# Output projection, norm and router logits of one batch entry placed inside the attention stage, behind the next entry's attention

## The edit

`attn_out` is gone, and `attend` has become `attend_out`. The numerators and sums of a group go from SBUF to SBUF. When an entry's four groups are done, VectorE inverts its sums; they go to DRAM and come back broadcast over the 16 rows of each head (`share`), in place of the matmul. The rest of the entry's output work is put at fixed steps `q` (0 to 15, group times 4 plus `c`) of the next entry, with one spare bank `pX`, each use of which waits for the reading of the one before. That bank comes from the column scores, which have two banks in place of three and signal each bank by itself. In layer 1 the two heads of a pair share one bank and one exponential for `c` of 2 and 3. The order of the column and row scores within a pair is changed, as the diff shows. Layer 1 holds 5 groups of inputs in place of 6. The last entry's output work follows the last group. The load of the expert weights `down`, which ran beside the output stage of layer 0, is issued behind that of `gate_up` as routing begins.

```diff
+    E = gate.shape[1]
+    NB = 5 if causal else 6
...
+    NUSE = 12 if causal else 16
+    USES = 5
...
-        pST = [m.ps(f"pST{u}", [P, T]) for u in range(3)]
+        num = [m.sb(f"num{w}", [P, DC, T]) for w in range(2)]
+        sums = [m.sb(f"sums{w}", [P, T // 8]) for w in range(2)]
+        share = m.sb("share", [P, DC, T])
+        oT = m.sb("oT", [P, DC, T])
+        xin = m.sb("x", [P, BT, D])
+        xT = m.sb("xT", [P, DC, T])
+        wsb = m.sb("wo", [P, DC, D])
+        gsb = m.sb("gate", [P, DC, E])
+        if bo is not None:
+            bsb = m.sb("bo", [P, D])
+        nm = Norm(m, 1)
+        pST = [m.ps(f"pST{u}", [P, T]) for u in range(2)]
         pS = [m.ps(f"pS{u}", [P, 2, T]) for u in range(2)]
         pO = m.ps("pO", [P, T])
...
+        pX = m.ps("pX", [P, T])
...
+        def use(i, c, j):
+            return i * NUSE + (c * G + j if not causal or c < 2 else 2 * G + (c - 2) * 2 + j // 2)
...
+        def bank(b, k):
+            return pX[:, :] if b < B - 1 else (pX[:, :], pST[0][:, :], pX[:, :], pST[1][:, :], pS[0][:, 0, :])[k]
...
-            def o_out(i):
+            def o_move(i):
+                g, b = i % NG, i // NG
+                half = (g % 2) * (P // 2)
+                if b > 1:
+                    sp.wait_ge(s_oT, (b - 1) * DC)
                 sp.wait_ge(s_o, i + 1)
-                sp.dma_start(o[i], osb[i % NG][:, :]).then_inc(s_os[i % NG], 16)
+                sp.dma_start(sums[b % 2][g * 2 * HD:(g + 1) * 2 * HD, :], osb[g][1:P:2 * HD, :]).then_inc(s_os[g], 16)
+                sp.dma_start(num[b % 2][half:half + P // 2, g // 2, :], osb[g][0:P:2, :]).then_inc(s_os[g], 16)
...
+            def x_load(b):
+                if b > 0:
+                    sp.wait_ge(s_pr, (b - 1) * USES + 2)
+                sp.dma_start(xin[:, :, :], x[b * T:(b + 1) * T, :].rearrange("(t p) d -> p t d", p=P)).then_inc(s_x, 16)
...
+            def inverses(b):
+                sp.wait_ge(s_rec, b + 1)
+                sp.dma_start(rd[b].rearrange("h (a t) -> (h a) t", a=8), sums[b % 2][:, :]).then_inc(s_rst, 16)
+                if b > 0:
+                    sp.wait_ge(s_oT, b * DC)
+                sp.wait_ge(s_rst, (b + 1) * 16)
+                for c in range(DC):
+                    sp.dma_start(share[:, c, :], rd[b, c * NH // DC:(c + 1) * NH // DC, :].rearrange("h (a t) -> h a t", a=1)
+                                 .broadcast_to((NH // DC, HD, T))).then_inc(s_rd, 16)
...
+            def x_store(b):
+                sp.wait_ge(nm.s_xn, b + 1)
+                sp.dma_start(x_out[b * T:(b + 1) * T, :].rearrange("(t p) d -> p t d", p=P), nm.xn[0][:, :, :]).then_inc(s_out, 16)
...
             for i in range(GROUPS):
+                b, s = i // NG - 1, i % NG
                 if i + 1 < GROUPS:
                     maxima_in(i + 1)
                 if i > 0:
-                    o_out(i - 1)
+                    o_move(i - 1)
+                if s == 1 and b >= 0:
+                    inverses(b)
                 if i + NB - 1 < GROUPS:
                     if i > 0:
                         sp.wait_ge(s_pv, i * KC)
                     load(i + NB - 1)
-            o_out(GROUPS - 1)
-            for g in range(NG):
-                sp.wait_ge(s_os[g], 16 * B)
+                if b >= 0 and s == 0:
+                    x_load(b)
+                    if b > 0:
+                        xT_store(b - 1)
+                if b >= 0 and s == 3:
+                    x_store(b)
+            o_move(GROUPS - 1)
+            inverses(B - 1)
...
+            def col_scores(i, c, p, u):
                 r = i % NB
-                n = i * NST + c * G + 2 * p
+                n = use(i, c, 2 * p + u)
+                both = causal and c >= 2
                 lo = c * P if causal else 0
-                for u in range(2):
-                    wait(pe, s_exp, n + u - 2)
-                    rows = slice(0, 2 * QKM) if causal else slice(u * P // 2, u * P // 2 + QKM)
-                    last = pe.matmul(pST[(n + u) % 3][:, lo:T], ks[r][rows, p, c * P:(c + 1) * P],
-                                     qs[r][rows, 2 * u + p if causal else p, lo:T], start=True, stop=True)
-                last.then_inc(s_st, 1)
+                cols = slice(u * (T - lo), (u + 1) * (T - lo)) if both else slice(lo, T)
+                if u == 0 or not both:
+                    wait(pe, s_exp, n - 1)
+                rows = slice(0, 2 * QKM) if causal else slice(u * P // 2, u * P // 2 + QKM)
+                last = pe.matmul(pST[n % 2][:, cols], ks[r][rows, p, c * P:(c + 1) * P],
+                                 qs[r][rows, 2 * u + p if causal else p, lo:T], start=True, stop=True)
+                if u == 1 or not both:
+                    last.then_inc(s_st, 1)
...
+            def output(b, h):
+                if h == 0:
+                    pe.wait_ge(s_oT, (b + 1) * DC)
+                if h == 0 or b < B - 1:
+                    wait(pe, s_pr, b * USES + h)
+                for t in range(2):
+                    for c in range(DC):
+                        last = pe.matmul(bank(b, h)[:, t * D:(t + 1) * D], oT[:, c, (2 * h + t) * P:(2 * h + t + 1) * P], wsb[:, c, :],
+                                         start=(c == 0), stop=(c == DC - 1))
+                last.then_inc(s_px, 1)
+            def turn(b, c):
+                if c == 0:
+                    pe.wait_ge(nm.s_xn, b + 1)
+                if b < B - 1:
+                    pe.wait_ge(s_pr, b * USES + 2 + c)
+                for t in range(BT):
+                    last = pe.transpose(bank(b, 2 + c)[:, t * P:(t + 1) * P], nm.xn[0][:, t, c * P:(c + 1) * P], ident[:, :])
+                last.then_inc(s_px, 1)
+            def router(b):
+                pe.wait_ge(s_pr, b * USES + 4)
+                for t in range(BT):
+                    for c in range(DC):
+                        last = pe.matmul(bank(b, 4)[:, t * E:(t + 1) * E], xT[:, c, t * P:(t + 1) * P], gsb[:, c, :],
+                                         start=(c == 0), stop=(c == DC - 1))
+                last.then_inc(s_px, 1)
...
+            def behind(i, c):
+                b, q = i // NG - 1, i % NG * KC + c
+                if b < 0:
+                    return
+                if q == 7:
+                    output(b, 0)
+                elif q == 9:
+                    output(b, 1)
+                elif q == 13:
+                    turn(b, 0)
+                elif q == 14:
+                    turn(b, 1)
+                elif q == 15:
+                    router(b)
...
                 for c in range(KC):
-                    col_scores(i, c, 0)
-                    if more:
-                        row_scores(i + 2, c, 0)
-                    if not causal:
-                        if c > 1:
-                            sums_before(i, c - 1)
-                        elif c == 0 and i > 0:
-                            sums_before(i - 1, KC - 1)
-                    col_scores(i, c, 1)
-                    if more:
-                        row_scores(i + 2, c, 1)
+                    for p in range(2):
+                        col_scores(i, c, p, 0)
+                        if causal and c >= 2:
+                            col_scores(i, c, p, 1)
+                        if more:
+                            out = row_bank(i + 2, c, p)
+                            if causal:
+                                for u in range(2):
+                                    row_mask(out, c, u)
+                            row_scores(out, i + 2, c, p, 1)
+                            if causal and c < 2:
+                                col_scores(i, c, p, 1)
+                            row_scores(out, i + 2, c, p, 0).then_inc(s_s, 1)
+                        elif causal and c < 2:
+                            col_scores(i, c, p, 1)
+                        if not causal:
+                            col_scores(i, c, p, 1)
+                        if p == 0 and not causal:
+                            if c > 1:
+                                sums_before(i, c - 1)
+                            elif c == 0 and i > 0:
+                                sums_before(i - 1, KC - 1)
                     if c > 0:
                         values(i, c - 1)
                     elif i > 0:
@@ -471,11 +671,17 @@
                             sums_above(i - 1)
                     if c == 0 and i + 1 < GROUPS:
                         turn_maxima(i + 1)
+                    behind(i, c)
...
+            for h in range(2):
+                output(B - 1, h)
+            for c in range(DC):
+                turn(B - 1, c)
+            router(B - 1)
...
+            def turned(b, c):
+                act.wait_ge(s_px, b * USES + 3 + c)
+                if xT_out is not None:
+                    wait(act, s_xTo, b * 16)
+                act.copy(xT[:, c, :], bank(b, 2 + c)).then_inc(s_pr, 1)
...
+                b, q = i // NG - 1, i % NG * KC + c
+                if b < 0:
+                    return
```

(301 more changed lines are left out.)

535 lines of the change are left out of this document (132 added, 403 removed).

## What the kernel has to compute

```python
attn = softmax(q @ k.T / sqrt(16))      # layer 0: softmax over all keys, then the upper triangle set to 0
                                        # layer 1: the upper triangle masked before the softmax
x = layernorm(x + (attn @ v) @ Wo + bo) # layer 1 has no bo
logits = x @ gate                       # 32 experts, best 4 per token (layer 0); 8 experts, best 2 in all (layer 1)
x = layernorm(x + experts(x, logits))
```

## Baseline

| what | value |
| --- | --- |
| time, median of 3 runs (lowest, highest) | 1218.05 us (1213.13, 1224.09) |
| the profiled execution, its time and its span | 1225.26 us, 1223.5 us |
| TensorE busy, with its granted clock over the span | 953.9 us (78%), 0.847 |
| VectorE, ScalarE, GpSimd busy | 626.5, 458.9, 441.7 us |
| maxima of the row scores, VectorE, 256 times | 257.3 us busy, 1024 ns each |
| exponentials, ScalarE, 512 times | 236.6 us busy, 514 ns each |
| `attended` stored by the attention stages | 32 times 256 KB, 2.1 us from issue to landing |
| `a_q` loaded from `q_parts` | 64 times 128 KB, 4.1 us from issue to landing |

### One profiled run, no edit

One profiled execution on the slowest core, in us unless ns is written; L12 is line 12 of the kernel. 1 busy time (PEld: TensorE's weight loads), 2 busy tenths in 40 slices (PEclk: granted clock), 3 DMA queues, 4 the chain that ended last, 5 costly groups with the idle time before them and its releaser, 6 DMA issues. The chain is left out here.

```text
span 1223.5 us, 17962 instructions
## 1 busy us (share of the span) xinstructions
PE 953.9 (78%) x5608; PEld 610.8 (50%) x5609; DVE 626.5 (51%) x1150; ACT 458.9 (38%) x1036; POOL 441.7 (36%) x676
## 2 busy tenths in 40 slices
PE   8739999995932588888705762999999695999996
PEld 4413333331721466666503331555554274899996
DVE  4556888851628544444324543565552263444444
ACT  2205878882001333333201110465665113544442
POOL 4813454553300356555377703123332014500000
PEclk9956999997855799999956785699997586999999
DMA  6876555305660144444544757755520527200000
GB/s 189 250 128 101 97 118 99 70 28 170 152 258 0 37 136 135 134 130 126 129 155 134 245 184 139 116 110 119 110 67 27 170 104 237 83 18 1 17 17 17
DMA packets 103666, 139.42 MB, mean 114 GB/s; under 512 B 27856, under 2 KB 67408, under 8 KB 103376
## 3 DMA queue, kind: packets, MB, share of 16 engines
q1 hardware_dynamic: 94944, 107.44, 34.4%
q0 software_dynamic: 7680, 20.98, 6.6%
q10 hardware_dynamic: 976, 10.16, 2.6%
HBM read 85.59 MB, written 52.43 MB: 113 GB/s over the span
## 5 line engine op out<-in xcount | busy, mean ns | idle before, releaser
L528 DVE TENSOR_REDUCE a_mx<-a_pS 128x2 f32<-128x1024 f32 (+3 forms) x256 | 257.3, 1024 | 113.9 <-PE a_pS L394 72.0
L505 ACT ACTIVATE a_pt<-a_pST 128x512 f32<-128x512 f32 (+3 forms) x512 | 236.6, 514 | 121.2 <-PE a_pST L413 116.4
L413 PE MATMUL a_pST<-a_q,a_k 50*128 50x512 f32 (+4 forms) x512 | 158.4, 450 | 10.8 <-ACT a_pt L505 10.1
L413 PEld LDWEIGHTS a_pST<-a_q,a_k 50*128 50x128 f32 (+1 forms) x512 | 77.8, 199 | 121.2 <-ACT a_pt L505 95.2
L585 POOL TENSOR_SCALAR_AFFINE_SELECT a_pt<-a_pt 128x512 f32<-128x512 f32 x128 | 81.3, 635 | 115.9 <-ACT a_pt L505 111.6
L1196 POOL DMA_INDIRECT e_xin<-x,e_cur x96 | 94.0, 979 | 75.7 <-POOL e_cur L1193 55.2
L418 PE MATMUL a_pO<-a_pt,a_v 128*32 128x512 f32 (+3 forms) x1024 | 102.9, 476 | 1.8 <-POOL a_pt L585 1.4
L1632 DVE TENSOR_TENSOR f_h_low<-f_h,f_h_high 128x512 fp32r<-128x512 f32 x64 | 51.9, 813 | 98.5 <-ACT f_h_high L1579 98.5
L398 PE MATMUL a_pS<-a_k,a_q 48*128 48x512 f32 x256 | 66.0, 466 | 26.0 <-DMA a_vr<-v 18.8
L1127 PE MATMUL e_pG<-moe_gate_up,e_xT 128*128 x384 | 83.2, 341 | 2.7 <-DVE e_xT L1176 1.9
L394 PE MATMUL a_pS<-a_k,a_q 96*128 96x128 f32 (+3 forms) x256 | 77.6, 388 | 0.0
(11 more groups left out here) (193 smaller groups left out, 1644.8 us busy)
## 6 DMA issues: line engine op xcount, KB each, us to landing
expert_rows<-e_yout SPq DMA_DIRECT2D x24, 512.0 KB, 3.2
a_q<-q_parts SPq DMA_DIRECT2D x64, 128.0 KB, 4.1
a_k<-k_parts SPq DMA_DIRECT2D x64, 128.0 KB, 4.3
attended<-a_o SPq DMA_DIRECT2D x32, 256.0 KB, 2.1
moe_gate_up<-gate_up ACTq DMA_DIRECT2D x1, 6144.0 KB, 18.9
a_q<-q_parts SPq DMA_DIRECT2D x64, 64.0 KB, 4.3
a_k<-k_parts SPq DMA_DIRECT2D x64, 64.0 KB, 4.3
a_vr<-v SPq DMA_DIRECT2D x32, 128.0 KB, 4.5
```

What stands on the lines that cost most here:

```text
L413: last = pe.matmul(pST[(n + u) % 3][:, lo:T], ks[r][rows, p, c * P:(c + 1) * P], qs[r][rows, 2 * u + p if causal else p, lo:T], start=True ...
L505: act.activation(pt[c][:, j, lo:T], pST[n % 3][:, lo:T], ACT.Exp, scale=SCALE).then_inc(s_exp, 1)
L528: dve.tensor_reduce(mx[i % 2][:, :, p * KC + c], out[:, :, 0:W], AX.X, ALU.max).then_inc(s_mx, 1)
```

## A guess before measuring

The prediction took TensorE as nearly always busy in attention (163.35 of 170 us), with output stages uncovered behind it. Sum: 1218 - 58 (tails) + 32 (TensorE work) + 15 (waits) - 4 (column scores) = 1203 us, range 1180 to 1228.

## Timing with the edit

New time over old: 1.041, so slower.

The kernel with the change takes 1268.49 us (median of 4 runs, 1260.87 to 1271.28) where the kernel before takes 1216.89 us on the same footing: 1.041 times as long (95% interval 1.034 to 1.047), slower by about 51 us. The forecast was 1203 us. The profiled execution of after took 1269.13 us, its span is 1267.4 us.

A forecast was written before the change was run, and what follows sets the result against it.

The forecast's parts named there:

- output work of six entries inside attention: Three entries' output work per layer moves into attention: 32 us of exposed TensorE work and 15 us of waiting for inverses.
- The tails: Output stages behind attention, 60.4 and 59.6 us, shrink to one entry's chain of 31 us, saving 58 us in all.
- The wait for the inverses: At step 6 of attention VectorE waits for late inverses: 2 to 3 us for each of six entries, 15 us in all.
- The work on TensorE: Inserted output work in attention: 20 us a stage on TensorE, about 16 of it showing, 32 us over both stages.
- The columns: Attention's column scores: two banks couple TensorE and ScalarE tighter; signals per bank and joint exponentials give back about 4 us net.
- The weights `down`, loaded later: The load of `down`, issued later, should be hidden by routing; no time was added for it.
- The forecast's way to the other side: Two-bank loop and in-order waits cost 1 us in each of 32 groups, inserted work shows in full: 1248 us.

## Review

### Why the prediction was wrong

The forecast was 1203 us, about 14 under the kernel before; it became 1268 us, 51 over it. The change trades a serial tail behind attention for work inside attention. The price of that work was set at less than half of what it is, and the price of the bank with the wrong sign. **The main cause of the loss is that attention's loop has no room for the inserted work: the six entries moved inside lengthened attention by 96.5 us, where 57.5 us of tail were saved. The column scores, with one bank less, cost another 13 us.** The terms one by one. The first two are read in the traces from the copies of `pO`, one at the end of every group; the 96.5 is the difference to the kernel before with the new column scores alone. The third is the difference of median times:

| term of the sum | forecast | measured |
| --- | --- | --- |
| tails behind the two stages | -58 us | -57.5 us |
| output work of six entries inside attention | +47 us (32 of TensorE, 15 of waiting) | +96.5 us (45.0 in layer 0, 51.5 in layer 1), of which 31 of waiting |
| column scores: two banks, new order | -4 us | +13 us (by the copies 13.8 in layer 0, -5.5 in layer 1) |

- **The tails: right.** One entry's chain was estimated at 31 us from the durations of its pieces; it took 31.0 and 31.7 us. The pieces, in layer 0: 10.7 us for the hops by DMA (11 in the forecast), 11.4 us on TensorE (13), and about 9 for the rest (7), so two small misses cancel.
- **The wait for the inverses: right mechanism, wrong size.** The forecast named it: SyncE stores the inverted sums only behind the second group's maxima, and VectorE holds up the next maxima meanwhile. It gave it 2 to 3 us for each entry; it was 4.5 to 8.3 us, 36.4 in all. The fetch was counted with 4.1 us to land, the median of the 128 KB loads; the two fetches of 256 KB were there only 5.3 to 9.1 us after their issue, and 5.3 also where no loads of a later group were issued behind them. With the store and the fetch moved ahead, right behind the inversion, the waits fell to 6.0 us and the kernel to 1237.07 us, 31 us faster.
- **The work on TensorE: the step that failed.** The forecast took 16 of 20 us in each layer as exposed, as if 163 us busy in 170 left a small part of the work to hide. With the waits for the inverses nearly gone, the inserted work still lengthened attention by 65 us (28.9 and 36.4), where TensorE needs 41 us for it (six times 6.8). Of the 65 us 60.5 are busy time of TensorE and 4.8 idle time. Nothing of the work hid. When half of the contraction was left out in the inserted work, 17 us of work, the kernel got 28 us faster; TensorE was busy 30.1 us less and idle 2.2 us more. And the granted clock of attention, 1.00 in nearly all of the kernel before, was 0.79 to 0.95 in the windows that carry output work, and still 0.85 to 0.97 with the waits nearly gone: the waits alone do not explain it. ScalarE gets its column scores later for each inserted block (it stood 2.8 us idle after a block of 1.99 us on TensorE), but little of that comes back as idle time of TensorE.
- **The columns: wrong sign.** The forecast let the signals per bank and the joint exponentials make up for the lost bank. The kernel before with the new column scores alone (two banks, a signal each, new order, joint exponentials) took 1229.92 us (+13). The same with three banks took 1197.81 us (-19). So in the new order the bank costs 32 us, and the rest of that part gives 19. The forecast had both effects and gave no source for their size, though the bank's could have been sought in the trace: in the kernel before, TensorE already waited 57 times, 35.9 us in all, from 120 to 250 us for ScalarE to read a column-score bank.
- **The weights `down`, loaded later: right.** From the last logits of layer 0 to the first copy of layer 1 it is 444.5 us before and 443.6 after.
- The forecast's way to the other side, 1248 us, had the inserted work in full and 1 us in each group for the bank. It is 20 us short of the result: its 56 us for the inserted work and the waits became 96.5, as even it has no price above TensorE's own time and puts 15 us on the waits, of which 31 could be gained back, while its 32 us for the two-bank loop are more than the 13 measured.

That last point touches how the busy share was read. The Trainium skill, "Perfetto Trace Analysis", section "Identifying the Most-Contended Engine", says that matmul busy time is a poor measure of how near TensorE is to its peak, as matmuls are pipelined. The traces agree: TensorE was busy 45.2 of 46.1 us in four groups of layer 0 before, and yet four such groups took only 44.7 us with three banks and the new order, and were 46.9 us busy of 49.6 with two banks, all at a granted clock of 1.00. Its section "Optimization Strategy" adds that a gap that comes back again and again can mean that there are too few PSUM buffers; here the waits of TensorE for a column-score bank rose from 33.6 to 46.5 us in 130 us when a third bank was taken away.

What stays open: how the 24 us between the 65 us of the inserted work (waits for the inverses nearly gone) and the 41 us that TensorE needs divide. About 5 us are idle time and 19 us are instructions of TensorE that take longer. That the lower clock is most of these 19 us is argued from the windows and not isolated: the same matmuls show as 44.5 or 46.9 us busy even at full clock, with three banks and with two. What keeps the clock down with little idle time is not shown.

### What to carry to other kernels

Here a chain that stood alone cost the sum of its pieces; the same work put into a loop whose limiting engine was busy 96% of the time cost more than its own time, and more again where an in-order engine waited for a transfer and where the loop lost a buffer. Before a PSUM bank is taken from a loop, measure the loop with the new buffers and the new order and nothing else: that single run showed 13 of the 51 us here, and its twin with all three banks a gain of 19 us that the change hid. When a step waits for a round trip through DRAM, look at the issuing queue: what stands ahead of the store in program order (6 us here) can be more than the transfer itself.

### What the runs showed of the hardware

- In the kernel after, the granted clock of TensorE was low for longer than the waits lasted. In layer 1 the window from 861 to 927 us had 0.79, though the wait for the first entry's inverses was over by 873; in the kernel before the same window had 1.00. From 896 to 902 us TensorE was busy all 6.00 us, with a granted clock of 0.50. With the waits nearly gone the clock was still 0.85 to 0.88 in layer 1.
- The first half of the projection took about twice as long after a wait of 7.67 us (weight loads of 3.06 us in all) as after one of 0.41 us (1.59 us).
- The store of 32 KB of inverses landed in 2.2 us in one place and in 4.5 us in another, where a load of 512 KB had been issued 2.2 us ahead of it.
